# All four parts of o0 and o5 in three fp32r passes: a two-layer transformer block on eight cores

## The chip, the cores and the metric

The kernel runs on the 8 cores of one Trainium2 chip. Each core computes one batch element, with no traffic between cores. The metric is the device time of the slowest core in microseconds, as a median over runs.

## The reference

The input x of a batch element is 128 tokens by 512. Four blocks follow one another, each added to x, each on a layer norm of x:

```python
x = x + L0_xattn(layernorm(x), ctx)      # 8 heads of 8, in four patches of 128
x = x + L0_ffn(layernorm(x))             # down(silu(gate) * up), inner width 1376
x = x + L1_xattn(layernorm(x), ctx)      # 32 query heads of 128, 8 groups of 4 on 8 K/V heads
x = x + L1_ffn(layernorm(x))             # w3(silu(x1) * x2) + b3, width 512
```

The change lies in the third block. For each of its 8 groups g the query projection uses the weight chunk `q<g>`; the heads are normalised (RMS), scored against K, put through a softmax and multiplied with V; and the result `out` (128 tokens by 4 heads of 128) is multiplied with the chunk `o<g>` of Wo and summed over all groups: `out @ Wo.T`.

## The kernel before

**Chunks.** All large weights are cut into 35 chunks of 512 by 512, each four parts of 128 rows. SyncE loads them in the order of STREAM into a ring of 10 slots (`stage`); a slot's next load waits until the chunk in it has been used (`chunk_used`). In the third block the order is q0 q1 q2 q3 v1 q4 o0 q5 o1 q6 o2 q7 o3 o4 o5 o6 o7, and then G, U, D of the last block.

**Two ways to multiply a part.** The helper `part` (lines 811 to 828) does one part, 128 rows by 512 columns, for TensorE (PE). An unsplit part is one fp32 product with the weights as they lie in `stage` (L825; two matmul records in the trace). A split part is three fp32r products: high activation times high weight (L820), low times high (L821), high times low (L822). For these the weights are taken apart first, two parts at a time, a "unit" of 128 by 1024: ScalarE (ACT) rounds a unit into `w_hi` (function `hi`, L342 via copy), and VectorE (DVE) takes `w_lo = stage - w_hi` (function `lo`, L520).

**Which parts are split.** `SPLIT_PARTS` says it per chunk. Of o0 to o7 parts 0 and 1 are always split. Parts 2 and 3 are split only for the groups in `FULL_OUT`, here o1 to o4; for o0, o5, o6 and o7 they are fp32. `UNITS` lists the units in the order of the stream, so an o chunk has one unit or two.

**When units are made.** The third block runs in steps s = 0 to 10. `MADE_TO` names for each step the unit up to which everything is to be made by its end, and `units_ahead(s)` counts the units of a step from it. Step 2 makes all up to the second unit of q5, step 7 all up to the first of o6. VectorE places the units of a step in two lots (lines 772 to 788):

```python
for s in range(2, STEPS):
    n = units_ahead(s)
    if s >= 3:
        out_low(s - 3)
    if s < KVH:
        variances(s)
    if s <= KVH:
        mask_scores(s - 1)
    between = n // 2 if s >= KVH - 1 else n // 3
    lo(between)
    ...                      # q_normalize(s), turned_prob(s - 2), reciprocals(s - 1)
    lo(n - between)
```

ScalarE does in a step: `out_copies(s - 3)`, `squares(s)`, n - n // 3 units, (in steps 6 to 8 a bias row), `exponentials(s - 1)`, n // 3 units, `turned_q(s)`.

**TensorE in a step** (lines 1111 to 1136): two parts of q(s + 1), `group_scores(s - 1)` (L1075), the other two parts of q(s + 1), `output(s - 3)` parts 2 and 3, `turn_prob(s - 2)` (four transposes, L850), `output(s - 3)` parts 0 and 1, `turn_q(s)` (four transposes, L850), `times_v(s - 2)` (L1088). Step 3 has no q parts; so `output(0)` parts 2 and 3 follow `group_scores(2)` directly. From step 7 on there are no q parts either; `output(5)` is in step 8.

**What feeds output.** `times_v(g)` writes the heads of group g, turned, to one bank of PSUM. For an unsplit pair ScalarE copies heads 2 and 3 to `oT` (128 by 256), then heads 0 and 1 to `oT_hi`, and VectorE makes `oT_lo` of heads 0 and 1 (`out_low`, L756). For a group in FULL_OUT ScalarE makes one `oT_hi` copy of 128 by 512, and VectorE makes `oT_lo` of heads 2 and 3 (L754, signals `oT_rest_ready`) and then of heads 0 and 1 (L756, signals `oT_lo_ready`). TensorE waits for `oT_ready` before part 2 in the one case, for `oT_rest_ready` in the other. Each engine's list of instructions is written out in program order.

Of the kernel before, what the change touches and what calls it, by code (L numbers as in the profile page):

```python
# [39 lines left out]
PARTS = {"d2": -(-LASTW // P)}  # L40
STAGES, SPLITS = 10, 4
UNSPLIT = WHOLE + ("g0", "u0", "q0", "q1", "D")
FULL_OUT = (1, 2, 3, 4)
SPLIT = [n for n in STREAM if n not in UNSPLIT]
SPLIT_AT = {name: i for i, name in enumerate(SPLIT)}
SPLIT_PARTS = {name: (2, KC) if name == "G" else
               (0, 2) if name[0] == "o" and int(name[1]) not in FULL_OUT else
               (0, PARTS.get(name, KC)) for name in SPLIT}
# [15 lines left out]
def used(name):  # L64

    return AT[name] + 1
# [17 lines left out]
def whole_outs(g):  # L84

    return sum(n not in FULL_OUT for n in range(g + 1))

# [14 lines left out]
def build(nc, A, out):  # L102
    with ExitStack() as ctx:
# [137 lines left out]
        def heads(bank, n=GROUP):  # L241
            return ps[:, bank].rearrange("p (h d) -> p h d", h=n)
# [97 lines left out]
        def _(act):  # L340
            def copy(o, i):
                return nc.scalar.activation(o, i, ACT.Copy)  # L342
# [118 lines left out]
            def out_copies(g):  # L461
                act.wait_ge(S["pv_done"], g + 1)
                if g >= 2:
                    act.wait_ge(S["chunk_used"], used(f"o{g - 2}"))
                if g in FULL_OUT:
                    copy(oT_hi[:, g % 2], heads(OT_BANK)).then_inc(S["oT_hi_ready"], 1)
# [43 lines left out]
        def _(dve):  # L510
# [236 lines left out]
            def out_low(g):  # L747
                dve.wait_ge(S["oT_hi_ready"], g + 1)
                if g not in FULL_OUT:
                    dve.wait_ge(S["oT_ready"], whole_outs(g))  # L750
                if g >= 2:
                    dve.wait_ge(S["chunk_used"], used(f"o{g - 2}"))
                if g in FULL_OUT:
                    V.tensor_tensor(oT_lo[:, g % 2, 2:4], heads(OT_BANK)[:, 2:4], oT_hi[:, g % 2, 2:4].bitcast(F32),  # L754
# [53 lines left out]
        def _(pe):  # L808
# [282 lines left out]
            def output(g, parts):  # L1091

                for h in parts:
                    if h < 2:
                        pe.wait_ge(S["oT_lo_ready"], g + 1)
                    elif g in FULL_OUT:
                        pe.wait_ge(S["oT_rest_ready"], FULL_OUT.index(g) + 1)
# [164 lines left out]
```

## Time and profile before

| what | value |
|---|---|
| median of 3 runs | 175.79 us (175.75 to 176.21) |
| the profiled execution | 175.25 us |
| its span on the slowest core, core 2 | 173.5 us |
| spans of the eight cores | 171.8 to 173.5 us |
| TensorE busy | 164.3 us (95%) |
| VectorE busy | 115.7 us (67%) |
| ScalarE busy | 94.4 us (54%) |
| GpSimd busy | 25.4 us (15%) |

The 1.75 us between the execution's time and its span lie before the first and after the last instruction. A TensorE record overlaps with the next one, so distances between the starts of records are what a product costs there.

### The profile page before, as it was taken

What the parts mean: (1) busy time and instruction counts of PE and PEld (TensorE: products, weight loads), DVE (VectorE), ACT (ScalarE), POOL (GpSimd) and SP (SyncE); (2) the same over time, 40 slices, a digit from 0 to 9 for tenths busy, and PEclk for the clock granted to TensorE, in tenths of its full rate; (3) what the DMA queues carried; (4) which work ended last, traced back from release to release, by engine and by line L of the source; (5) the groups of instructions that cost most, each with busy time, mean ns of one, the idle gap of its engine ahead of it and who ended that gap; (6) DMA issues with size and microseconds to landing.
All of it is one profiled execution on the core that took longest, in us unless ns stands there. A gap on an engine that the chain in (4) does not pass through costs nothing.

```text
span 173.5 us, 2311 instructions; the slowest of 8 cores (171.8 to 173.5 us)
## 1 busy us (share of the span) xinstructions
PE 164.3 (95%) x729; PEld 110.7 (64%) x729; DVE 115.7 (67%) x240; ACT 94.4 (54%) x184; POOL 25.4 (15%) x32
## 2 busy tenths in 40 slices
PE   6989998899999999999999999999999999879992
PEld 2565555346888864458857678787878666344940
DVE  1459626896998637557848999999779867451001
ACT  2342463689735267326936996757918645306110
POOL 8200000230090000041110202020504020010000
PEclk9999999998888888888888888888888888885887
DMA  5499999999999999999999853847000000000001
GB/s 145 107 111 325 325 316 331 325 292 312 287 326 357 340 338 340 355 340 346 353 317 327 300 176 125 272 183 246 2 0 0 0 0 4 0 0 0 0 0 60
DMA packets 7694, 34.62 MB, mean 200 GB/s; under 512 B 1410, under 2 KB 2690, under 8 KB 4100
## 3 DMA queue, kind: packets, MB, share of 16 engines
q1 hardware_dynamic: 7394, 34.45, 61.3%
q8 instruction: 6, 0.10, 0.3%
q10 hardware_dynamic: 290, 0.04, 0.1%
q14 instruction: 4, 0.03, 0.1%
HBM read 34.22 MB, written 0.26 MB: 199 GB/s over the span
## 4 chain that ended last, share of the span: by engine, by line
PE 68%; issue 10%; SPq 7%; DVE 5%; DMA 5%; ACT 2%; POOL 1%; POOLq 0%
PE ps L825 15%; PE ps L820 11%; PE ps L821 11%; PE ps L822 11%; PE ps L844 6%; PE ps L850 5%; DMA stage<-in_weights 5%; PE ps L1075 4%; PE ps L1088 3%; SPq L261 3%; SPq L262 2%; DVE w_lo L520 1%; PE ps L939 1%; PE ps L1024 1%; POOL bias_lo L335 1%
## 5 line engine op out<-in xcount | busy, mean ns | idle before, releaser
L520 DVE TENSOR_TENSOR w_lo<-stage,w_hi 128x1024 fp32r<-128x1024 f32 (+2 forms) x41 | 49.8, 1247 | 2.9 <-ACT w_hi L342 2.9
L342 ACT ACTIVATE w_hi<-stage 128x1024 fp32r<-128x1024 f32 (+2 forms) x41 | 39.8, 1016 | 3.5 <-PE ps L822 2.0
L820 PE MATMUL ps<-w_hi,hT_hi 128*128 128x512 f32 (+2 forms) x50 | 24.0, 480 | 0.0
L821 PE MATMUL ps<-w_hi,hT_lo 128*128 128x512 f32 (+2 forms) x50 | 20.0, 399 | 0.0
L822 PE MATMUL ps<-w_lo,hT_hi 128*128 128x512 f32 (+2 forms) x50 | 20.0, 399 | 0.0
L330 POOL TENSOR_TENSOR rq<-qvar,neghalf 128x4 f32<-128x4 f32 x8 | 9.0, 1120 | 71.0 <-DVE qvar L718 71.0
L825 PE MATMUL ps<-stage,hT 128*128 128x512 f32 x36 | 19.1, 687 | 0.3 <-ACT hT L342 0.2
L844 PE MATMUL ps<-stage,ctxT 128*128 128x512 f32 x32 | 17.6, 661 | 0.3 <-DMA stage<-in_weights 0.3
L825 PEld LDWEIGHTS ps<-stage,hT 128*128 128x128 f32 x36 | 7.7, 219 | 10.1 <-issue 8.9
L457 ACT ACTIVATE prob<-prob,negmax 128x128 f32<-128x128 f32 x32 | 12.4, 391 | 2.9 <-DVE negmax L730 2.7
L821 PEld LDWEIGHTS ps<-w_hi,hT_lo 128*128 128x128 f32 x50 | 11.0, 220 | 2.8 <-issue 1.8
L820 PEld LDWEIGHTS ps<-w_hi,hT_hi 128*128 128x128 f32 x50 | 11.0, 220 | 2.8 <-issue 1.8
L820 PE MATMUL ps<-w_hi,oT_hi 128*128 128x512 f32 x24 | 12.1, 503 | 0.1
L822 PEld LDWEIGHTS ps<-w_lo,hT_hi 128*128 128x128 f32 x50 | 10.9, 219 | 1.5
L1075 PEld LDWEIGHTS ps<-kT,qT 128*128 128x128 f32 x64 | 9.9, 222 | 2.3 <-ACT qT L342 1.9
L821 PE MATMUL ps<-w_hi,oT_lo 128*128 128x512 f32 x24 | 10.4, 433 | 0.0
L822 PE MATMUL ps<-w_lo,oT_hi 128*128 128x512 f32 x24 | 10.4, 433 | 0.0
L745 DVE COPY pT<-ps 128x512 f32<-128x512 f32 x8 | 5.5, 686 | 6.7 <-PE ps L850 6.7
L1075 PE MATMUL ps<-kT,qT 128*128 128x128 f32 x64 | 9.9, 307 | 0.0
L1088 PE MATMUL ps<-pT,v 128*128 128x512 f32 x16 | 9.8, 700 | 0.0
L825 PE MATMUL ps<-stage,oT 128*128 128x512 f32 x16 | 9.3, 713 | 0.5 <-ACT oT L342 0.5
L342 ACT ACTIVATE qT<-ps 128x512 f32<-128x512 f32 x8 | 4.8, 596 | 8.6 <-PE ps L850 8.6
(146 smaller groups left out, 262.8 us busy)
## 6 DMA issues: line engine op xcount, KB each, us to landing
stage<-in_weights SPq DMA_DIRECT2D x28, 1024.0 KB, 16.7
stage<-in_weights SPq DMA_DIRECT2D x2, 704.0 KB, 23.9
stage<-in_weights SPq DMA_DIRECT2D x4, 256.0 KB, 11.2
stage<-in_weights SPq DMA_DIRECT2D x1, 768.0 KB, 17.0
x<-in_x SPq DMA_DIRECT2D x1, 256.0 KB, 2.7
wst<-in_wst SPq DMA_DIRECT2D x1, 256.0 KB, 3.1
ctx_nat<-in_ctx SPq DMA_DIRECT2D x1, 256.0 KB, 5.9
ctxT<-in_ctxT SPq DMA_DIRECT2D x1, 256.0 KB, 9.8
```

The lines of the kernel that those rows point to most:

```text
L330: V.tensor_tensor(rq[:], qvar[:], neghalf[:, 0:GROUP], ALU.pow).then_inc(S["rq_ready"], 1)
L342: return nc.scalar.activation(o, i, ACT.Copy)
L457: e = nc.scalar.activation(prob[:, g % 2, h], prob[:, g % 2, h], ACT.Exp, bias=negmax[:, g % 2, h:h + 1], scale=-1.0, accum_out=den[:, g % ...
L520: V.tensor_tensor(w_lo[:, at, a:b, :w], stage[:, at, a:b, :w], w_hi[:, s, a:b, :w].bitcast(F32), ALU.subtract).then_inc(S["lo_ready"], 1)
L820: T.matmul(o, s_hi, m_hi, start=start, stop=False)
L821: T.matmul(o, s_lo, m_hi, start=False, stop=False)
L822: last = T.matmul(o, s_hi, w_lo[:rows, slot_of(name), p, cols], start=False, stop=stop)
L825: last = T.matmul(o, src[0], stage[:rows, slot_of(name), p, cols], start=start, stop=stop)
L844: last = T.matmul(ps[:, KV_BANKS[i]], ctxT[:, p], stage[:, slot_of(name), p], start=p == 0, stop=p == KC - 1)
L850: last = T.transpose(heads(bank)[:, k], src(k), ident[:])
L1075: last = T.matmul(heads(S_BANK)[:, h], qT[:, g % 2, h], kT[:, g], start=True, stop=True)
L1088: T.matmul(ps[:, OT_BANK], v[:, g], pT[:, g % 2].rearrange("p h n -> p (h n)"), start=True, stop=True)\
```

## The change

One constant. With it o0 and o5 get a second unit each (43 units where there were 41), all four of their parts are split, and their `oT_hi` and `oT_lo` are made as those of o1 to o4. `MADE_TO` is unchanged, and counts through the new list: `units_ahead(2)` is 4 where it was 3, `units_ahead(7)` is 2 where it was 1, and all other steps keep their counts.

```diff
-FULL_OUT = (1, 2, 3, 4)
+FULL_OUT = (0, 1, 2, 3, 4, 5)
```

The functions that read the constant and whose work changes with it are these:

```python
def out_copies(g):                                   # ScalarE
    ...
    if g in FULL_OUT:
        copy(oT_hi[:, g % 2], heads(OT_BANK)).then_inc(S["oT_hi_ready"], 1)
    else:
        copy(oT[:, g % 2], heads(OT_BANK)[:, 2:4]).then_inc(S["oT_ready"], 1)
        copy(oT_hi[:, g % 2, 0:2], heads(OT_BANK)[:, 0:2]).then_inc(S["oT_hi_ready"], 1)
```

## Rows read from the trace of the kernel before

**Rows 1.** The page: busy time, the chain that ended last, busy share of the DMA.
```profile
PE 164.3 (95%) x729; PEld 110.7 (64%) x729; DVE 115.7 (67%) x240; ACT 94.4 (54%) x184; POOL 25.4 (15%) x32
...
DMA  5499999999999999999999853847000000000001
...
PE 68%; issue 10%; SPq 7%; DVE 5%; DMA 5%; ACT 2%; POOL 1%; POOLq 0%
```
**Rows 2.** Timeline of PE, step 3: start, length, engine, line, tile.
```profile
94.59 1.24 PE L1075 MATMUL ps<-kT,qT 128*128 128x128 f32 x8
95.66 2.28 PE L825 MATMUL ps<-stage,oT 128*128 128x512 f32 x4
97.76 0.70 PE L850 MATMUL ps<-ident,prob 128*128 128x128 f32 x4
...
99.87 0.70 PE L850 MATMUL ps<-ident,q_norm 128*128 128x128 f32 x4
100.39 1.23 PE L1088 MATMUL ps<-pT,v 128*128 128x512 f32 x2
```
**Rows 3.** Timeline of PE, steps 7 and 8.
```profile
131.20 0.55 PE L820 MATMUL ps<-w_hi,oT_hi 128*128 128x512 f32 x1
...
132.90 0.70 PE L850 MATMUL ps<-ident,prob 128*128 128x128 f32 x4
...
135.00 0.70 PE L850 MATMUL ps<-ident,q_norm 128*128 128x128 f32 x4
...
136.58 1.25 PE L1075 MATMUL ps<-kT,qT 128*128 128x128 f32 x8
137.65 2.28 PE L825 MATMUL ps<-stage,oT 128*128 128x512 f32 x4
139.75 0.70 PE L850 MATMUL ps<-ident,prob 128*128 128x128 f32 x4
```
**Rows 4.** Timeline of DVE, end of step 2 to start of step 4.
```profile
91.65 0.69 DVE L745 COPY pT<-ps 128x512 f32<-128x512 f32 x1 [2.96 <-PE ps L850]
...
93.07 2.35 DVE L520 TENSOR_TENSOR w_lo<-stage,w_hi 128x1024 fp32r<-128x1024 f32 x2
95.49 0.42 DVE L756 TENSOR_TENSOR oT_lo<-ps,oT_hi 128x256 fp32r<-128x256 f32 x1
95.98 0.69 DVE L715 TENSOR_REDUCE qsum<-q_sq 128x4 f32<-128x512 f32 x1
...
98.82 0.69 DVE L723 TENSOR_TENSOR q_norm<-ps,rq 128x512 f32<-128x512 f32 x1
...
101.17 3.49 DVE L520 TENSOR_TENSOR w_lo<-stage,w_hi 128x1024 fp32r<-128x1024 f32 x3
104.57 0.42 DVE L754 TENSOR_TENSOR oT_lo<-ps,oT_hi 128x256 fp32r<-128x256 f32 x1
...
105.24 0.68 DVE L715 TENSOR_REDUCE qsum<-q_sq 128x4 f32<-128x512 f32 x1
```
**Rows 5.** Timeline of ACT, the copies after times_v(0) and times_v(4).
```profile
94.80 0.38 ACT L342 ACTIVATE oT<-ps 128x256 f32<-128x256 f32 x1 [0.46 <-PE ps L1088]
...
130.09 0.60 ACT L342 ACTIVATE oT_hi<-ps 128x512 fp32r<-128x512 f32 x1 [0.46 <-PE ps L1088]
```
**Rows 6.** Timeline of DVE, steps 7 and 8.
```profile
130.72 0.42 DVE L754 TENSOR_TENSOR oT_lo<-ps,oT_hi 128x256 fp32r<-128x256 f32 x1
...
133.46 0.69 DVE L723 TENSOR_TENSOR q_norm<-ps,rq 128x512 f32<-128x512 f32 x1 [0.29 <-POOL rq L330]
...
137.48 0.42 DVE L756 TENSOR_TENSOR oT_lo<-ps,oT_hi 128x256 fp32r<-128x256 f32 x1 [0.55 <-ACT oT_hi L342]
```
**Rows 7.** Timeline of PE, the first work after its last long idle.
```profile
156.00 1.07 PE L850 MATMUL ps<-ident,xn 128*128 128x128 f32 x4 [1.20 <-DVE xn L561]
```
**Rows 8.** Windows: length, busy by engine, PEclk, DMA share, GB/s.
```profile
94.70:100.60 5.90, 5.90 (x28) 4.29 (x27) 5.45 (x17) 5.80 (x15) 1.01 (x1) 0.81 0.77 271
156.00:160.00 4.00, 3.95 (x9) 1.99 (x9) 0.96 (x2) 2.68 (x4) 0.00 (x0) 0.55 0.00 0
```

## The prediction

> **What bounds the kernel now.** I read the page first. TensorE is busy for 164.3 of 173.5 us and holds 68% of the chain that ended last, VectorE 5% [rows 1]. The DMA's busy tenths are 0 from the 29th of the 40 slices on (from about 122 us), so in the later steps no weight is waited for [rows 1]. The stretch of the first change has the granted clock at 0.81 and TensorE busy in all of its 5.90 us, and the windows show two more engines nearly full there: VectorE 5.45, ScalarE 5.80 [rows 8]. So what TensorE gains counts, and what VectorE gets on top can turn into a wait. That must be read from the order of work on each engine, so the timelines of the three engines around output(0) and output(5) come next.
>
> **TensorE's own work.** Four parts change from fp32 to three fp32r products: parts 2 and 3 of o0 and of o5. Two fp32 parts take 2.10 us from start to the start of the next transposes (95.66 to 97.76, 137.65 to 139.75) [rows 2, 3]. Two split parts, o4's, take 1.70 us from start to transposes (131.20 to 132.90), when they begin after a wait [rows 3]. Six products in an unbroken stream come to 0.10 to 0.15 less, about 1.58, since the first then needs no refill. So 0.40 us a pair is saved behind a wait and 0.53 without one: 0.8 to 1.05 us in all, if the operands are there.
>
> **ScalarE.** It gets two units more, some 0.95 to 1.05 us each, one in step 2 and one in step 7, and its copy of 128 by 256 followed by another becomes one of 128 by 512, 0.60 us as in step 7 (130.09), against 0.38 for the copy that TensorE waited for [rows 5]. In step 2 the unit is cheap: the copy of v that ScalarE does next waits for TensorE. In step 7 it puts off the exponentials; that is priced below.
>
> **VectorE in step 2, the decisive place.** units_ahead(2) goes from 3 to 4, but n // 3 stays 1. So the first lot keeps its one unit, and the new one falls into the last lot, which stands directly ahead of out_low(0) in program order. Now this lot is two units from 93.07, and out_low(0) starts at 95.49 [rows 4]. Three units in a row take from 101.17 to the next start at 104.57, 3.40 us [rows 4]. So out_low(0) starts at 93.07 + 3.40 = 96.47. The fp32 parts did not wait for VectorE at all: they took oT, which ScalarE began to copy at 94.80, and TensorE started them at 95.66, before VectorE had its subtraction done [rows 2, 4, 5]. The split parts do wait for it, for the L754 of heads 2 and 3: 96.47 + 0.42 = 96.89. TensorE follows such a subtraction by 0.06 us (130.72 + 0.42 = 131.14, then 131.20) [rows 3, 6]. It starts o0 part 2 at 96.95 instead of 95.66.
>
> Counted from group_scores(2) at 94.59, the transposes of prob began 3.17 us later; now it is 96.95 - 94.59 + 1.70 = 4.06 us. **+0.89 us**, the saving already in it. Queued on TensorE behind the waiting part are those transposes, o0 parts 0 and 1, turn_q(3) and times_v(1).
>
> What is late next: out_low now has two subtractions, 0.67 us from the first to variances (104.57 to 105.24), so variances(3) starts at 97.14 instead of 95.98, and q_normalize(3), 2.84 us behind it, at 99.98 instead of 98.82 [rows 4]. It ends at 100.67; TensorE wants it at 99.87 + 0.89 = 100.76 [rows 2]. Just in time. The copy of pT starts 0.6 us after q_normalize, at 100.58, and takes 0.69; with 0.06 TensorE can go on at 101.32, against 100.39 + 0.89 = 101.28 [rows 2, 4]. That adds 0.04, so **+0.93 us** for o0. From pT to the following lot are 1.42 us (91.65 to 93.07), so the lot of 101.17 starts at 102.0, 0.83 late [rows 4]. VectorE is then less late than TensorE, so the distances between them in steps 4 to 6 are those of now or better, and nothing gives the 0.93 back: TensorE has no idle time there.
>
> The Trainium skill says on this point (TensorE: Matmul & The Clock Gate, section on the array's 16 sub-arrays, under engine queue depths) that ScalarE and VectorE are strict FIFO, and only TensorE pulls weight loads ahead. By that rule a subtraction whose operand is ready waits behind the whole lot, which speaks against this change; if it could pass, o0 would give 0.5 us back instead.
>
> **VectorE in step 7 and output(5).** Here n goes from 1 to 2, n // 2 from 0 to 1: the new unit stands between mask_scores(6) and q_normalize(7). q_normalize(7) starts at 133.46 after 0.29 idle, so VectorE was free at 133.17 [rows 6]; a unit takes 3.40 / 3 = 1.13; q_normalize starts at 134.3 and ends at 135.0, while TensorE wants it at 135.00: up to 0.06 of a wait [rows 3, 4]. The copy of pT follows at 134.9 and ends at 135.6; times_v(5) comes 0.52 after turn_q as in step 3, so at 135.52 now and at 135.66 then, +0.14 [rows 2, 3]. Then the longer copy to oT_hi: it starts as soon after times_v(5) as the one of step 3 does, 94.80 there being 0.21 behind the start of group_scores at 94.59, so at 136.58 + 0.14 + 0.21 = 136.93, and ends at 137.53 [rows 2, 3, 5]. VectorE is through with its second lot at 134.9 + 1.42 + 1.13 = 137.45, so the subtraction starts at 137.56, and TensorE at 137.56 + 0.42 + 0.06 = 138.04 instead of 137.65 [rows 3, 4, 6]. With 1.70 for the pair the transposes start at 139.74, against 139.75 [rows 3]. **0.0 us** for o5: the saving of 0.4 pays for its own wait. The exponentials of step 7, some 0.4 us late by ScalarE's unit, are needed by turn_prob(6) only after output(5) parts 2 and 3, so they are covered by those; uncovered they would cost these 0.4.
>
> Steps 9 and 10 and the last block keep their work, and start by the sum later.
>
> **The sum.** +0.93 + 0.0 = +0.93 us: the span goes from 173.5 to 174.4, the execution from 175.25 to 176.2. That execution was 0.54 below the median of the runs, so for the median it is 175.79 + 0.93 = 176.7 us.
>
> **What the trace does not show, and its bounds.** o0's wait: if out_low(0) were in time it is -0.53; if VectorE's three units also ran without overlap (3 x 1.22 instead of 3.40) [rows 4] it is +1.2. o5: -0.53 if both operands are there, +0.4 if the late exponentials are not covered. I take +0.93 and 0.0 since both are worked out from rows of the same operations in the same order. The ends: -1.05 and +1.6.
>
> **The rivals.**
>
> *The split is ready in time (faster).* One mechanism: TensorE finds out_low done at both places and keeps 1.05 us: 174.7 us. For it speaks that VectorE idles 2.96 us in step 2, right before pT [rows 4], which would swallow the unit. Against it: the unit stands behind that idle time. It decides in this way only if out_low(0) ends before 95.6, so starts before 95.2; the two units of now alone last until 95.42.
>
> *Only the chain of the copy costs (no change).* If the unit did go into the idle time, out_low(0) would start at 95.5 and TensorE at 95.97, 0.3 late, against 0.40 saved; with 0.0 for o5 the time stays at 175.7. The same verdict comes if a wait later in the block gives back half of the 0.93, as 176.2. Against it: n // 3 of 4 is 1, and no idle time of TensorE in steps 3 to 6 to give it back.
>
> *The new wait drops the clock (more than forecast).* At the end TensorE sits idle for 1.20 us, after the bias products, and then runs at a mean granted clock of 0.55 for 4 us, at the lower level of 1.2 GHz for most of it [rows 7, 8]. The wait at o0 is 1.29 us long. The same 4 us there would lose (0.81 - 0.55) / 0.81 x 4 = 1.3 us: 178.0 us. Against it: here full products of 512 columns run on both sides of the wait, where at the end one-row bias products came first, as the program has them. The Trainium skill has the rule that too little activity gates the clock to 1.2 GHz (same page, on the clock gate); the end of this trace agrees, and no row here shows whether a lone wait of this kind does it.
>
> *o5 costs too.* If q_normalize(7) or the exponentials come later than worked out, up to +0.5 more: 177.2 us.
>
> **How the numbers follow.** This kernel's runs scatter by 0.46 us, so 0.3% (0.53 us) is about what a measurement can tell from no change. Chances: the forecast 0.66 (own range 176.3 to 177.0); ready in time 0.06; no change 0.14; more at o5 0.09; clock 0.05. The predicted time is that of the first. The range 176.0 to 177.2 holds the first, half of no change and most of o5. Slower by over 0.3%: the forecast's share above 176.32, 0.63, with 0.14 of the last two, 0.77. Within: 0.14 and 0.03, 0.17. Faster: 0.06.
>
> **What would show it.** In the changed profile: in step 3 a lot of three w_lo units ahead of L754, L754 about 1.9 us after the start of group_scores(2), and then L820 instead of L825; before it about 1.3 us idle of TensorE, released by oT_lo; turn_prob(1) 4.06 us after group_scores(2). In step 7 one w_lo between mask_scores and q_normalize, and 3.15 to 3.2 us from group_scores(7) to the transposes of prob (3.17 now). Wrong it would be if the three units did not stand ahead of L754, if TensorE idled for less than 0.8 us there, or if the clock left 0.81 between 95 and 140 us.

## The result, and the profile after

The changed kernel takes 177.17 us (median of 11 runs, 176.2 to 178.26), the one before 175.65 us on the same chips (11 runs, 175.37 to 176.9). The ratio is 1.0073 with a 95% interval of 1.0044 to 1.0102: slower by 0.8 to 1.8 us, 1.28 in the middle. The ratio leaves out the executions in which the two dies differed in speed, so it isn't the quotient of the two medians, which differ by 1.52 us. Forecast were 176.7 us and +0.93 us.

First the timeline of TensorE (PE) in step 3, on the slowest core, core 6. It answers to [rows 2]. Columns: start, length, engine, line, operation, tile, and in brackets the idle time before it and what ended it.

```profile
93.50 1.23 PE L1088 MATMUL ps<-pT,v 128*128 128x512 f32 x2
94.55 1.24 PE L1075 MATMUL ps<-kT,qT 128*128 128x128 f32 x8
96.91 0.55 PE L820 MATMUL ps<-w_hi,oT_hi 128*128 128x512 f32 x1 [1.11 <-DVE oT_lo L754]
...
98.60 0.70 PE L850 MATMUL ps<-ident,prob 128*128 128x128 f32 x4
...
100.71 0.71 PE L850 MATMUL ps<-ident,q_norm 128*128 128x128 f32 x4
101.27 1.34 PE L1088 MATMUL ps<-pT,v 128*128 128x512 f32 x2
```

Where the fp32 pair followed group_scores(2) at once, TensorE now sits idle for 1.11 us and is released by VectorE's L754. From start to start the pair comes 96.91 - 94.55 = 2.36 us after group_scores(2), where it came after 1.07: 1.29 us later, as forecast; the idle row is shorter because the record of group_scores, 1.24 us, reaches beyond the 1.07. From group_scores(2) to the transposes of prob it is 98.60 - 94.55 = 4.05 us (4.06 forecast, 3.17 before). VectorE (DVE) on the same core, answering to [rows 4]:

```profile
91.61 0.69 DVE L745 COPY pT<-ps 128x512 f32<-128x512 f32 x1 [2.97 <-PE ps L850]
...
93.03 3.49 DVE L520 TENSOR_TENSOR w_lo<-stage,w_hi 128x1024 fp32r<-128x1024 f32 x3
96.43 0.42 DVE L754 TENSOR_TENSOR oT_lo<-ps,oT_hi 128x256 fp32r<-128x256 f32 x1
96.77 0.41 DVE L756 TENSOR_TENSOR oT_lo<-ps,oT_hi 128x256 fp32r<-128x256 f32 x1
97.10 0.68 DVE L715 TENSOR_REDUCE qsum<-q_sq 128x4 f32<-128x512 f32 x1
...
99.92 0.69 DVE L723 TENSOR_TENSOR q_norm<-ps,rq 128x512 f32<-128x512 f32 x1
100.53 0.68 DVE L745 COPY pT<-ps 128x512 f32<-128x512 f32 x1
```

The third w_lo stands behind the 2.97 us of idle time and ahead of L754. ScalarE had the operand ready more than a microsecond earlier: its oT_hi copy began at 94.76 and took 0.60 us, so it was done at 95.36, and L754 started at 96.43.

```profile
94.76 0.60 ACT L342 ACTIVATE oT_hi<-ps 128x512 fp32r<-128x512 f32 x1 [0.46 <-PE ps L1088]
```

Steps 7 and 8 on TensorE, answering to [rows 3]:

```profile
129.82 1.23 PE L1088 MATMUL ps<-pT,v 128*128 128x512 f32 x2
...
135.99 0.71 PE L850 MATMUL ps<-ident,q_norm 128*128 128x128 f32 x4
136.55 1.34 PE L1088 MATMUL ps<-pT,v 128*128 128x512 f32 x2
137.72 1.24 PE L1075 MATMUL ps<-kT,qT 128*128 128x128 f32 x8
139.03 0.55 PE L820 MATMUL ps<-w_hi,oT_hi 128*128 128x512 f32 x1
...
140.73 0.69 PE L850 MATMUL ps<-ident,prob 128*128 128x128 f32 x4
```

output(5) starts 1.31 us after group_scores(7) (1.07 before), and the transposes of prob 3.01 us after it (3.17 before). times_v(5) has a record of 1.34 us; times_v(4) has 1.23.

**A finer measure.** The block can be measured on each core by itself: the distance from times_v(0), the first L1088, to the transposes of the last layer norm, the first L850 on xn. It is the same on all eight cores within 0.02 us. Worked out from the starts of those records, with the steps from one times_v to the next:

```
            times_v 0->1   1->2   2->3   3->4   4->5   5->6   6->7   to layer norm   sum
before          6.85       9.48   9.48   9.48   6.69   6.33   5.49       8.66        62.46
changed         7.77       9.59   9.48   9.48   6.73   6.28   5.49       8.65        63.47
```

So +1.01 us: +1.03 by steps 3 and 4, -0.01 by steps 7 and 8, and the rest is rounding. Nothing of the change hides in step 2 ahead of the stretch: from group_scores(1) to times_v(0) are 9.99 us before and 9.99 to 10.00 with the change, on every core. What lies before and behind this stretch varies from core to core in one and the same execution: times_v(0) starts at 91.8 to 93.5 us before and 91.9 to 94.0 with the change, and from the last layer norm's transposes to the start of the last add it takes 14.3 to 15.2 and 14.3 to 15.5 us. The two profiled spans differ by 2.0 us, and 0.9 of that is such a tail: 15.22 us on core 6 against 14.32 on core 2 before. Windows of core 6 (length, busy by engine, PEclk, DMA) for the new wait and for the tail:

```profile
94.55:97.00 2.45, 1.34 (x10) 1.13 (x9) 2.45 (x4) 2.24 (x4) 0.00 (x0) 0.81 0.94 311
...
157.00:161.00 4.00, 3.95 (x9) 1.97 (x9) 0.93 (x2) 2.68 (x4) 0.00 (x0) 0.50 0.00 0
161.00:162.00 1.00, 1.00 (x3) 0.48 (x2) 0.00 (x0) 0.00 (x0) 0.00 (x0) 0.50 0.00 0
```

The clock stayed at 0.81 through the new wait, and through 95 to 140 us. In the tail it was at 0.50, the level of 1.2 GHz, for five microseconds after TensorE's last long idle, where core 2 before had a mean of 0.55 over four [rows 8]. The change doesn't make this: cores 0 and 7 of the kernel before also have 0.50 from 155 to 160 us, and the longest tails of that execution, 15.2 us.

### The profile page after: what moved, and what is told of

Its sections match the earlier page's. It is cut to its first block, busy times and chain, and to the rows that moved or that the text cites. A ratio compares the mean times of both kernels' runs of the same rounds, so it can differ in the third digit from the quotient of the medians.

```text
span 175.5 us, 2324 instructions; the slowest of 8 cores (172.9 to 175.5 us)
## 1 busy us (share of the span) xinstructions
PE 164.8 (94%) x733; PEld 111.8 (64%) x733; DVE 117.9 (67%) x244; ACT 96.3 (55%) x184; POOL 26.0 (15%) x32
## 4 chain that ended last, share of the span: by engine, by line
PE 56%; DMA 12%; issue 11%; SPq 8%; DVE 6%; ACT 3%; POOL 1%; POOLq 0%
DMA stage<-in_weights 12%; PE ps L820 10%; PE ps L821 10%; PE ps L822 10%; PE ps L825 10%; PE ps L844 5%; PE ps L850 4%; PE ps L1075 3%; DVE w_lo L520 3%; SPq L261 3%; PE ps L1088 3%; SPq L262 2%; SPq L272 2%; ACT w_hi L342 1%; PE ps L1024 1%
## 5 line engine op out<-in xcount | busy, mean ns | idle before, releaser
L520 DVE TENSOR_TENSOR w_lo<-stage,w_hi 128x1024 fp32r<-128x1024 f32 (+2 forms) x43 | 52.1, 1246 | 2.9 <-ACT w_hi L342 2.9
L342 ACT ACTIVATE w_hi<-stage 128x1024 fp32r<-128x1024 f32 (+2 forms) x43 | 41.7, 1017 | 3.4 <-PE ps L822 2.0
L820 PE MATMUL ps<-w_hi,hT_hi 128*128 128x512 f32 (+2 forms) x50 | 24.5, 489 | 0.0
L825 PE MATMUL ps<-stage,hT 128*128 128x512 f32 x36 | 19.6, 703 | 0.3 <-ACT hT L342 0.2
L820 PE MATMUL ps<-w_hi,oT_hi 128*128 128x512 f32 x28 | 14.0, 501 | 1.3 <-DVE oT_lo L754 1.1
L825 PEld LDWEIGHTS ps<-stage,hT 128*128 128x128 f32 x36 | 7.7, 219 | 10.1 <-issue 8.9
L821 PE MATMUL ps<-w_hi,oT_lo 128*128 128x512 f32 x28 | 12.1, 433 | 0.0
L822 PE MATMUL ps<-w_lo,oT_hi 128*128 128x512 f32 x28 | 12.1, 433 | 0.0
L1088 PE MATMUL ps<-pT,v 128*128 128x512 f32 x16 | 10.0, 714 | 0.0
L844 PEld LDWEIGHTS ps<-stage,ctxT 128*128 128x128 f32 x32 | 6.0, 205 | 4.6 <-issue 4.0
```

What stands on the lines that cost most here:

```text
L520: V.tensor_tensor(w_lo[:, at, a:b, :w], stage[:, at, a:b, :w], w_hi[:, s, a:b, :w].bitcast(F32), ALU.subtract).then_inc(S["lo_ready"], 1)
L820: T.matmul(o, s_hi, m_hi, start=start, stop=False)
L821: T.matmul(o, s_lo, m_hi, start=False, stop=False)
L822: last = T.matmul(o, s_hi, w_lo[:rows, slot_of(name), p, cols], start=False, stop=stop)
L825: last = T.matmul(o, src[0], stage[:rows, slot_of(name), p, cols], start=start, stop=stop)
L844: last = T.matmul(ps[:, KV_BANKS[i]], ctxT[:, p], stage[:, slot_of(name), p], start=p == 0, stop=p == KC - 1)
```

## The experiments

Ratios are to the kernel before, run in turn on the same chip; where none is given, the record has none. "Distance" is the measure above.

**One place at a time.** `FULL_OUT = (0, 1, 2, 3, 4)`:

> Only o0 is split in full (o5 stays as before). Measure: on every core the distance from times_v(0) (first L1088) to the first transposes of the last layer norm (L850 on xn), which is 62.46 us before and 63.47 us with the change. My theory (the third w_lo unit of the last lot of step 2 is the cost, all of it at o0): about 63.5 us, and 1.0 us slower than before. Rival (the two places share the cost): about 63.0 us.

Distance 63.49 to 63.50 us on the cores; 1.0122 (1.0063 to 1.018). The ratio says 1.1 to 3.2 us, the distance 1.03; two of the six executions have a core of 177.2 to 177.3 us at a mean clock of 0.833, which the distance of the profiled execution doesn't contain. `FULL_OUT = (1, 2, 3, 4, 5)`:

> Only o5 is split in full. My theory (o5's saving just pays its own wait): the distance from times_v(0) to the last layer norm's transposes stays at 62.4 to 62.5 us and the time is that of before. Rival (the unit between mask_scores(6) and q_normalize(7) costs as well): 62.9 to 63.0 us, 0.5 us slower.

Distance 62.45 to 62.46 us; 1.0002 (0.9969 to 1.0035). By the distance all of the loss is o0's, and o5 is even. On core 1 of each, times_v(0), times_v(1), times_v(4) and times_v(5), o0 alone first:

```profile
93.59 1.23 PE L1088 MATMUL ps<-pT,v 128*128 128x512 f32 x2
101.36 1.34 PE L1088 MATMUL ps<-pT,v 128*128 128x512 f32 x2
...
129.91 1.23 PE L1088 MATMUL ps<-pT,v 128*128 128x512 f32 x2
136.61 1.23 PE L1088 MATMUL ps<-pT,v 128*128 128x512 f32 x2
```
```profile
94.18 1.23 PE L1088 MATMUL ps<-pT,v 128*128 128x512 f32 x2
101.03 1.23 PE L1088 MATMUL ps<-pT,v 128*128 128x512 f32 x2
...
129.47 1.23 PE L1088 MATMUL ps<-pT,v 128*128 128x512 f32 x2
136.20 1.34 PE L1088 MATMUL ps<-pT,v 128*128 128x512 f32 x2
```

7.77 us from the first to the second with o0 alone, 6.85 with o5 alone. A times_v that came late behind the copy of pT has a record of 1.34 us where others have 1.23, and what follows it starts 0.11 us later.

**The unit in the idle time.** The changed kernel, with one line of VectorE's list different:

```diff
-                between = n // 2 if s >= KVH - 1 else n // 3
+                between = n // 2 if s >= KVH - 1 else 2 if s == 2 else n // 3
```

> The changed kernel, with the lots of VectorE in step 2 as two and two units instead of one and three: the extra unit goes ahead of q_normalize(2), into the 2.96 us in which VectorE waited for TensorE. My theory (only the place in VectorE's list costs): L754 starts at about 0.85 us after group_scores(2) instead of 1.88, output(0) comes 0.15 us earlier than before the change, and the distance is 62.3 to 62.5 us, 1.0 to 1.1 us faster than the change. Rival (VectorE's added work costs wherever it stands, since VectorE is full from step 3 on): the distance stays near 63.4 us.

Distance 62.43 to 62.45 us on the six cores that ran at a granted clock of 0.81; 1.0011 (0.9977 to 1.0044). The same units, the same products, and the loss is gone at this clock; the other two cores, at 0.98 to 1.00, come in the last section. TensorE on core 0, then VectorE:

```profile
94.41 1.24 PE L1075 MATMUL ps<-kT,qT 128*128 128x128 f32 x8
95.73 0.55 PE L820 MATMUL ps<-w_hi,oT_hi 128*128 128x512 f32 x1
...
97.43 0.70 PE L850 MATMUL ps<-ident,prob 128*128 128x128 f32 x4
```
```profile
86.69 2.36 DVE L520 TENSOR_TENSOR w_lo<-stage,w_hi 128x1024 fp32r<-128x1024 f32 x2
...
91.47 0.69 DVE L745 COPY pT<-ps 128x512 f32<-128x512 f32 x1 [1.83 <-PE ps L850]
...
95.25 0.42 DVE L754 TENSOR_TENSOR oT_lo<-ps,oT_hi 128x256 fp32r<-128x256 f32 x1
...
98.75 0.69 DVE L723 TENSOR_TENSOR q_norm<-ps,rq 128x512 f32<-128x512 f32 x1
99.36 0.68 DVE L745 COPY pT<-ps 128x512 f32<-128x512 f32 x1
```

VectorE's idle time ahead of pT falls from 2.97 to 1.83 us, by the 1.13 of the unit within 0.01; L754 starts 0.84 us after group_scores(2). TensorE's saving isn't there either: the next copy of pT ends at 100.04, times_v(1) starts at 100.09 with a record of 1.34, and the steps from times_v(0) on are 6.73 and 9.59 us, against 6.85 and 9.48 before. What step 3 wins, step 4 pays back.

**Is it the wait for L754?** The changed kernel, with turn_prob(1) moved ahead of output(0) parts 2 and 3 on TensorE, where it fills part of the wait:

```diff
-                if s == KVH + 1:
+                early = s == KVH + 1 or s in (3,)
+                if early:
                     turn_prob(s - 2)
                 if s >= 3:
                     output(s - 3, range(2, GROUP))
-                if s <= KVH:
+                if not early and s <= KVH:
                     turn_prob(s - 2)
```

> The changed kernel, with TensorE's transposes of prob in step 3 ahead of output(0) parts 2 and 3, where they fill 0.53 us of its wait for L754; VectorE's list is as with the change. Theory A (the step of my prediction: the time is lost in TensorE's wait for L754): the distance falls by about 0.5, to 62.95 us. Theory B (two chains end together: q_normalize(3) and the copy of pT come just as late, by VectorE's list alone): times_v(1) stays where it is, 7.7 us after times_v(0), and the distance stays at 63.4 us.

Distance 63.47 to 63.49 us, with 7.77 us from times_v(0) to times_v(1), as with the change; the ratio is 1.0034 (1.0004 to 1.0065), which overlaps with that of the change. Theory B. Core 6:

```profile
92.87 1.24 PE L1075 MATMUL ps<-kT,qT 128*128 128x128 f32 x8
93.94 0.70 PE L850 MATMUL ps<-ident,prob 128*128 128x128 f32 x4
95.22 0.55 PE L820 MATMUL ps<-w_hi,oT_hi 128*128 128x512 f32 x1 [0.58 <-DVE oT_lo L754]
...
98.98 0.75 PE L850 MATMUL ps<-ident,q_norm 128*128 128x128 f32 x4 [0.32 <-DVE q_norm L723]
99.58 1.34 PE L1088 MATMUL ps<-pT,v 128*128 128x512 f32 x2
```

The wait for L754 is halved, and what is won is waited for again: 0.32 us ahead of the transposes of q_norm, and times_v(1) comes 0.60 us behind these where it was 0.52 before the change.

**The spare unit alone.** The other way round: the kernel before, whose fp32 pair doesn't wait for L754, with one subtraction more in the last lot of step 2, into `gT_lo`, which nobody reads in that block:

```diff
+                    if spare:
+                        V.tensor_tensor(gT_lo[:].rearrange("p a k n -> p a (k n)"), stage[:, at, a:b, :w],
+                                        w_hi[:, s, a:b, :w].bitcast(F32), ALU.subtract)
+                        spare = False
...
-                lo(n - between)
+                lo(n - between, spare=s == 2)
```

> The kernel before (o0 and o5 unsplit in parts 2 and 3), with one spare w_lo subtraction of 128 by 1024 in the last lot of step 2, into a tile that nobody reads; TensorE's work is as before and its fp32 pair does not wait for L754. If only the wait for L754 costs, the distance from times_v(0) to the last layer norm's transposes stays at 62.46 us. If VectorE's list alone sets times_v(1), the spare unit costs 0.6 us by the copy of pT (1.13 less the 0.5 us that pT was early) and 0.1 for the refill: 63.1 to 63.2 us.

> The kernel of e5_extra_low_only again, to have it at the granted clock of 0.81, at which all my rows stand. Distance from times_v(0) to the last layer norm's transposes: 62.46 us if only the wait for L754 costs, 63.1 to 63.2 us if VectorE's list alone sets times_v(1).

The first execution had mean clocks of 0.976 to 1.0 on all cores, and distances of 58.34 to 58.39 us. In the second the six cores at 0.81 have 63.15 to 63.16 us. The rows of core 0 have lines four higher (L829, L854, L727, L1092 for L825, L850, L723, L1088):

```profile
91.31 1.23 PE L1092 MATMUL ps<-pT,v 128*128 128x512 f32 x2
92.37 1.24 PE L1079 MATMUL ps<-kT,qT 128*128 128x128 f32 x8
93.44 2.28 PE L829 MATMUL ps<-stage,oT 128*128 128x512 f32 x4
...
98.15 0.75 PE L854 MATMUL ps<-ident,q_norm 128*128 128x128 f32 x4 [0.34 <-DVE q_norm L727]
98.75 1.34 PE L1092 MATMUL ps<-pT,v 128*128 128x512 f32 x2
```

The fp32 pair starts at once, and still 0.70 us are lost: 0.59 by times_v(1), which comes 7.44 us after times_v(0) instead of 6.85, behind q_norm and pT, and 0.11 in the step after it. So of the 1.01 us 0.70 come from VectorE's unit alone, without any wait for L754. The 0.33 between 7.44 and the change's 7.77 is the length of one more subtraction on VectorE: for an unsplit o0 out_low(0) has one, with the change it has two, 0.34 us apart (96.43 and 96.77). No run has this second subtraction alone; by these rows VectorE's list accounts for all of the 0.92.

**Can the saving be kept?** The kernel of the third experiment with o5's unit made a step earlier, where VectorE idles as well, and turn_prob early in steps 7 and 8:

```diff
-... ("o5", 0), ("o6", 0), ...          # MADE_TO, steps 6 and 7
+... ("o5", 2), ("o6", 0), ...
-                if s == KVH + 1:
+                early = s == KVH + 1 or s in (7, 8)
+                if early:
...
-                if s <= KVH:
+                if not early and s <= KVH:
```

> The changed kernel with its two units in idle time of VectorE: o0's ahead of q_normalize(2), o5's in step 6 ahead of q_normalize(6); and TensorE's transposes of prob in steps 7 and 8 ahead of output(4) and output(5). If waits for VectorE's list and for L754 were what took TensorE's saving, o5 now keeps its 0.53 us and step 7 gives back its 0.35 us of wait too: the distance falls to 61.5 to 61.7 us, 0.8 to 0.9 below before. Rival (the split saves nothing that can be kept): 62.1 us, which is what the transposes alone would give.

> The kernel of e7_moved_prob_78 again, for rows at a granted clock of 0.81: 61.5 to 61.7 us if the waits had taken the saving, 62.1 us if only the transposes' place brings anything.

The first execution had mean clocks of 0.976 to 0.989 on all cores and distances of 57.76 to 57.81 us, which can't be held against 62.46. At 0.81: 61.55 to 61.56 us; 0.9953 (0.9914 to 0.9993). Its control, the kernel before with turn_prob early in steps 7 and 8 alone:

> The kernel before with only the transposes of prob in steps 7 and 8 ahead of output(4) and output(5). It takes the 0.35 us of wait in step 7 and nothing in step 8, where the fp32 pair does not wait: 62.1 us, 0.35 us below before. Rival (no gain of its own, since VectorE is late in step 7 all the same): 62.46 us.

62.09 to 62.10 us on the two cores at 0.81: the 0.37 us are step 7's, the other 0.54 need the split. On this control's other six cores, which ran at the higher clock, the distance is 57.22 to 57.27 us. Against these the 57.8 of the version above is a loss of 0.5 us: where it wins 0.54 at 0.81, it loses as much at the higher clock. Then a unit of o1 moved from step 3 into step 2, four of step 2's now five units ahead of q_normalize(2), none ahead of q_normalize(3), and turn_prob early in step 3 too (the diff is against the version with both units moved):

```diff
-                between = n // 2 if s >= KVH - 1 else 2 if s == 2 else n // 3
+                between = {2: 4, 3: 0}.get(s, n // 2 if s >= KVH - 1 else n // 3)
-... ("q5", 2), ("q6", 2), ...          # MADE_TO, steps 2 and 3
+... ("o1", 0), ("q6", 2), ...
-                early = s == KVH + 1 or s in (7, 8)
+                early = s == KVH + 1 or s in (3, 7, 8)
```

> As e7_moved_prob_78, and one unit more (the first of o1) goes from step 3 to step 2, step 3 has no unit ahead of q_normalize(3), and its transposes of prob too come ahead of output(0). If VectorE's list in step 3 is what bounds times_v(1), 0.4 to 0.5 us more come back: 61.0 to 61.2 us, the time 1.3 us below before. Rival (the four units ahead of q_normalize(2) delay times_v(0) or the lots fall late for q5): no gain over e7_moved_prob_78, 61.6 us or more.

> The kernel of e8_relief_step3 again, for rows at a granted clock of 0.81: 61.0 to 61.2 us, and 1.3 us faster than before, if VectorE's list bounds step 3; 61.6 us or more if not.

61.04 to 61.05 us; 0.9936 (0.9912 to 0.996), with 174.16 us against 175.37. This version is faster than the kernel before, and by the distance (61.05 against 63.47) than the changed one. Its first execution, at the higher clock, has 56.93 to 56.98 us, 0.3 less than the control. Core 4, TensorE:

```profile
93.21 1.23 PE L1088 MATMUL ps<-pT,v 128*128 128x512 f32 x2
94.26 1.24 PE L1075 MATMUL ps<-kT,qT 128*128 128x128 f32 x8
95.33 0.70 PE L850 MATMUL ps<-ident,prob 128*128 128x128 f32 x4
95.76 0.53 PE L820 MATMUL ps<-w_hi,oT_hi 128*128 128x512 f32 x1
...
99.53 1.23 PE L1088 MATMUL ps<-pT,v 128*128 128x512 f32 x2
```

6.32 us between the two times_v, 0.53 less than before the change: that is o0's whole saving. The unit had to leave step 3 for it: with the unit there times_v(1) came right behind the copy of pT (100.04, then 100.09, in the third experiment), and earlier transposes couldn't have moved it. Whether moving the unit is enough by itself, without the early transposes in step 3, wasn't run.

## Why the prediction was right, and where it was not

- **TensorE's saving, 0.53 a pair unhindered, 0.40 behind a wait.** Both seen: 0.53 in the last version, 1.70 us for the pair behind a wait in the third experiment (95.73 to 97.43). Right.
- **The unit's place.** Lot of three, behind the idle time, L754 at 1.88 us after group_scores(2) (1.88 worked out). The third experiment moves only the place and takes the loss away at 0.81. VectorE kept the order of its list: L754's operand was there at 95.36, and it started at 96.43, behind the whole lot. The Trainium skill's rule of strict FIFO for VectorE (TensorE: Matmul & The Clock Gate, section on the array's 16 sub-arrays, under engine queue depths) agrees with this row.
- **+0.89 at L754, +0.04 at pT.** As sizes right: 7.77 - 6.85 = 0.92 for 0.93. As an account of what the wait costs it was too simple. It put 0.89 on the wait for L754, called q_norm just in time and charged 0.04 to pT, though by its own numbers pT, ready at 101.32, came last. q_norm and pT are a second chain of nearly the same length, set by VectorE's list alone: halving the first wait brought nothing, and the spare unit without any such wait cost 0.70.
- **"so the distances between them in steps 4 to 6 are those of now or better".** This step failed by 0.11 us. times_v(1), once waited for, takes 1.34 instead of 1.23 us, and the next step is 9.59 instead of 9.48. The prediction had counted a refill (the longer first record behind a wait) for the split pair but not for this second short wait.
- **o5: 0.0.** -0.01 measured. q_normalize and pT set times_v(5) back by 0.04, not 0.14, and 0.11 of refill followed. One sign was worked out wrongly: 3.15 to 3.2 us from group_scores(7) to the transposes of prob was announced, but the prediction's own terms give 139.74 - (136.58 + 0.14) = 3.02, and 3.01 was measured.
- **The rivals.** "Ready in time" didn't happen; "no change" happened when its condition was made (62.44 against 62.46); the clock stayed at 0.81 in the wait; "o5 costs too" didn't happen at 0.81.
- **The total.** 0.93 forecast, 1.01 by the distance, 1.28 by the ratio, whose interval holds both. The median itself moved by 1.52 us, to 177.17: above the forecast's own range, which ended at 177.0, and just inside the full one, which ended at 177.2. About 0.5 us of that shift lies outside the measured stretch, where the cores of one execution differ by more than that and no row shows the change at work. That the median still fell inside the range is in part luck.

## What to carry to other kernels

An operation that has room on an engine by its busy share may still land behind the idle time and ahead of what others wait for: look where the planner's integer division puts it. When a wait is found, follow the next two hand-overs of the same engine before giving the wait the whole price, since a chain just as late may stand right behind it. Measure between two fixed records on each core: here that resolved 0.02 us, where whole times had intervals of a microsecond. And say at which clock a gain was seen: one version here won 0.54 us at one clock and lost 0.5 at another.

## What the runs showed of the hardware

Core 2 before has a granted clock of 1.00 until about 39 us and 0.81 from there to the tail, which makes its mean of 0.849. In other executions some cores kept a higher one: 0.98 to 1.00 over the third block (84 to 145 us), with means of mostly 0.95 to 1.0. They always came in pairs of neighbours, cores 0 and 1, 2 and 3, 4 and 5, or 6 and 7. Of the 159 executions on record, of all these kernels, 84 had no such pair, 41 one, 11 two, 16 three and 7 all four (counting means above 0.87). The first execution with the spare unit had spans of 160.0 to 164.4 us, all at the higher clock; the second had 161.8 us on core 4 (0.989) beside 174.0 on core 1 (0.842).

Rows of two executions can be compared only at the same clock, since TensorE's products get shorter and VectorE's operations don't. On core 0 of the version with both units moved, at the higher clock, times_v(0) has a record of 1.02 us, and a unit of VectorE one of 1.22 (at 92.15). At 0.81 these are 1.23 and 1.22 us. So VectorE's list binds more there. The distances, each from the cores at that clock:

```
                                          at 0.81            at 0.98 to 1.00
o0's unit moved                           62.43 to 62.45     58.36 to 58.39
both units moved, early in 7 and 8        61.55 to 61.56     57.76 to 57.81
the last version                          61.04 to 61.05     56.93 to 56.98
before, early in 7 and 8                  62.09 to 62.10     57.22 to 57.27
before, with the spare unit               63.15 to 63.16     58.34 to 58.39
```

At the higher clock only the last version beats the control. Up to times_v(2) the spare unit costs 0.96 us there (7.70 + 8.91 against 6.56 + 9.09) where it costs 0.70 at 0.81. The kernel before and the changed one have no trace at the higher clock.
